# Value products of head group 0's narrow steps in twos, and a split last expert unit, in an eight-core attention and mixture-of-experts kernel

### What is the reference?

```python
x = x + attention(layernorm(x), W_qkv, W_proj)     # causal softmax, 16 heads, spectrally scaled weights
x = x + moe(layernorm(x))                          # 8 experts, top 2, and a shared expert of width 512
x = x + x_ * softplus(x_ @ W1.T + b1) * bc         # x_ = layernorm(x), bc = sum((x_ @ W2.T + b2) * (x_ @ W3.T + b3))
x = x + moe(layernorm(x))                          # the same weights again

def moe(x):
    scores = softmax(x @ gate_w.T + gate_b)
    top_w, top_i = top_k(scores, 2)
    gate = sum(one_hot(top_i, 8) * top_w[..., None], axis=1)
    outs = [(silu(x @ w1[e].T + b1[e]) * (x @ w3[e].T + b3[e])) @ w2[e].T + b2[e] for e in range(8)]
    return einsum('etd,te->td', outs, gate) + (silu(x @ ws1.T + bs1) * (x @ ws3.T + bs3)) @ ws2.T + bs2
```

### What does the change do?

Steps 8 to 15 of head group 0 are treated as those of group 3: `halved(k)` steps share a `pr` buffer in twos (an even step in the upper or lower half of it, by `shift`), and their value products are issued in the odd step for two steps, k-3 and k-2, where before each step issued those of k-2. `prob_turn`, `prob_place` and `prob_free` count the buffers anew. Groups 1 and 2 stay as they are. For the last expert unit (u = 39) the two token tiles go to two different PSUM banks, tile 0 to the unit's own and tile 1 to that of unit 38, after unit 38 has been added (`s_acc`); tile 0 has a signal of its own (`s_y0`), its addition too (`s_acc0`), and each tile of the last half is stored by a DMA of its own.

```diff
--- before.py
+++ after.py
@@ -181,27 +181,34 @@
     return lo <= QB * j < hi
 
 
+def halved(k):
+
+    return k >= LAST0 or (joined(k) and STEPS[k][0] == 0)
+
+
+def prob_turn(k):
+
+    return sum(not halved(i) or i % 2 == 0 for i in range(k + 1)) - 1
+
+
 def prob_place(k):
 
-    if k < LAST0:
-        return k % PRING, 0
-    t = k - LAST0
-    return t // 2 % PRING, t % 2 * HALF - STEPS[k][2]
+    _, j, _, hi = STEPS[k]
+    return prob_turn(k) % PRING, j % 2 * HALF - (hi - HALF) if halved(k) else 0
 
 
 def prob_free(k):
 
-    if k < LAST0:
-        return k - PRING + 1
-    t = k - LAST0
-    return LAST0 - PRING + t // 2 + 1 if t < 2 * PRING else k - 2 * PRING + 1
+    j = STEPS[k][1]
+    return max(i + 1 for i in range(k) if prob_place(i)[0] == prob_place(k)[0] and prob_turn(i) < prob_turn(k)
+               and (not halved(i) or not halved(k) or (STEPS[i][1] - j) % 2 == 0))
 
 
 def values_behind(k):
 
-    if k < LAST0:
-        return [k - LAG] if k >= LAG else []
-    return [k - LAG - 1, k - LAG] if (k - LAST0) % 2 else []
+    if k >= NSTEP or halved(k):
+        return [k - LAG - 1, k - LAG] if k % 2 else []
+    return [k - LAG] if k >= LAG else []
 
 
 def masks_through(k):
@@ -483,7 +490,7 @@
             sem(n) for n in ("s_upa", "s_upb", "s_silu", "s_h", "s_hhi", "s_hlo", "s_y", "s_acc"))
         s_dp, s_dz, s_dbc, s_dab, s_de, s_dl, s_dr, s_dx = (
             sem(n) for n in ("s_dp", "s_dz", "s_dbc", "s_dab", "s_de", "s_dl", "s_dr", "s_dx"))
-        s_out = sem("s_out")
+        s_out, s_y0, s_acc0 = sem("s_out"), sem("s_y0"), sem("s_acc0")
         s_b2z, s_b2, s_b2h, s_b2l, s_gth = (sem(n) for n in ("s_b2z", "s_b2", "s_b2h", "s_b2l", "s_gth"))
 
         block = ctx.enter_context(nc.Block())
@@ -509,6 +516,10 @@
                 t = x if SEQ[n] == "q" else xs[xs_of[n]]
                 return [t[:, i, :] for i in range(TPC)]
             return [x[:, HT * half_of[n] + i, :] for i in range(HT)]
+
+        def down_ps(u, t):
+
+            return py[(u + (t if u == NU - 1 else 0)) % 2][:, t * D:(t + 1) * D]
 
         @block.sync
         def _(sp):
@@ -649,11 +660,15 @@
             for e in range(7, NE):
                 load_expert(e)
 
-            for c in range(2):
-                sp.wait_ge(s_acc, (2 + c) * NE + NE)
-                sp.dma_start(out[c * HALF:(c + 1) * HALF, :].rearrange("(t p) d -> p t d", p=P),
-                             x[:, c * HT:(c + 1) * HT, :]).then_inc(s_out, 16)
-            sp.wait_ge(s_out, 32)
+            sp.wait_ge(s_acc, NU - NE)
+            sp.dma_start(out[0:HALF, :].rearrange("(t p) d -> p t d", p=P), x[:, 0:HT, :]).then_inc(s_out, 16)
+            for t in range(HT, QT):
+                if t == HT:
+                    sp.wait_ge(s_acc0, 1)
+                else:
+                    sp.wait_ge(s_acc, NU)
+                sp.dma_start(out[t * P:(t + 1) * P, :], x[:, t, :]).then_inc(s_out, 16)
+            sp.wait_ge(s_out, 3 * 16)
 
         @block.gpsimd
         def _(pool):
@@ -1218,7 +1233,7 @@
                     lhs = vt[:, j, VW * (HPG * g + h):VW * (HPG * g + h) + 32]
                     rows = slice(32 * h, 32 * h + 32)
                     if g < NG - 1:
-                        mm = pe.matmul(po[rows, w0:CH], lhs, pr[i][:, h, w0:CH], start=(j == 0), stop=(j == KT - 1))
+                        mm = pe.matmul(po[rows, w0:CH], lhs, pr[i][:, h, w0 + shift:CH + shift], start=(j == 0), stop=(j == KT - 1))
                     else:
                         to = po_b if lo == 0 else po
                         mm = pe.matmul(to[rows, w0 - lo:HALF], lhs, pr[i][:, h, w0 + shift:end + shift],
@@ -1378,12 +1393,17 @@
                     pe.wait_ge(s_b2l, 1)
                 for t in range(HT):
                     ts = slice(t * P, (t + 1) * P)
-                    o = py[u % 2][:, t * D:(t + 1) * D]
+                    o = down_ps(u, t)
+                    if u == NU - 1 and t == 1:
+
+                        pe.wait_ge(s_acc, u)
                     if e == EXP:
                         pe.matmul(o, gate_t[ph % 2][0:BROWS, ts], b2[0:BROWS, :], start=True, stop=False)
                     for kk in range(KC):
                         mm = three(o, hh[u % HRING][0][:, kk, ts], hh[u % HRING][1][:, kk, ts], whi[e][:, 2, kk, :], wlo[e][:, 2, kk, :],
                                    kk == 0 and e != EXP, kk == KC - 1)
+                    if u == NU - 1 and t == 0:
+                        mm.then_inc(s_y0, 1)
                 mm.then_inc(s_y, 1)
 
 
@@ -1674,13 +1694,18 @@
 
             def add_expert(u):
                 ph, e = divmod(u, NE)
-                dve.wait_ge(s_y, u + 1)
+                if u < NU - 1:
+                    dve.wait_ge(s_y, u + 1)
                 dve.wait_ge(s_gate, ph + 1)
                 if u > 0:
                     dve.wait_ge(s_acc, u)
                 for t in range(HT):
                     xs_ = x[:, HT * (ph % 2) + t, :]
-                    i = dve.scalar_tensor_tensor(xs_, py[u % 2][:, t * D:(t + 1) * D], gate[ph % 2][:, t, e:e + 1], xs_, ALU.mult, ALU.add)
+                    if u == NU - 1:
+                        dve.wait_ge(s_y if t else s_y0, NU if t else 1)
+                    i = dve.scalar_tensor_tensor(xs_, down_ps(u, t), gate[ph % 2][:, t, e:e + 1], xs_, ALU.mult, ALU.add)
+                    if u == NU - 1 and t == 0:
+                        i.then_inc(s_acc0, 1)
                 i.then_inc(s_acc, 1)
 
             def gate_inputs(c):
```

### Where does the old version spend its time?

One profiled execution on the slowest core, in us unless ns is written; L12 is line 12 of the kernel. 1 busy time (PEld: TensorE's weight loads), 2 busy tenths in 40 slices (PEclk: granted clock), 3 DMA queues, 4 the chain that ended last, 5 costly groups with the idle time before them and its releaser, 6 DMA issues.

```text
span 386.8 us, 7587 instructions; the slowest of 8 cores (385.6 to 386.8 us)
## 1 busy us (share of the span) xinstructions
PE 372.3 (96%) x2816; PEld 299.9 (78%) x2818; DVE 271.3 (70%) x643; ACT 221.6 (57%) x397; POOL 163.5 (42%) x242
## 2 busy tenths in 40 slices
PE   6898999999999999998999999999999999999996
PEld 6677655555555565465598999999999999999996
DVE  5885756988898898654358786668947688475443
ACT  1685554477677778778856744456345464443331
POOL 4659932434324624640358690140442314322231
PEclk9999999999999999999999999999999999999999
DMA  7859688299220002040083000000000000000000
GB/s 183 252 197 256 189 168 150 72 225 244 59 80 19 3 7 77 3 164 2 3 200 143 2 2 1 2 0 2 3 1 2 2 0 2 3 27 2 0 3 27
DMA packets 12416, 26.80 MB, mean 69 GB/s; under 512 B 3181, under 2 KB 5080, under 8 KB 11992
## 3 DMA queue, kind: packets, MB, share of 16 engines
q1 hardware_dynamic: 11494, 25.71, 25.0%
q10 hardware_dynamic: 886, 0.61, 0.7%
HBM read 20.09 MB, written 5.78 MB: 67 GB/s over the span
## 4 chain that ended last, share of the span: by engine, by line
PE 80%; DVE 9%; ACT 5%; issue 2%; DMA 2%; POOL 1%; ACTq 0%; DVEq 0%; POOLq 0%
PE ps L1054 10%; PE ps L1055 10%; PE ps L1056 10%; PE bank L1177 8%; PE bank L1221 6%; PE bank L1054 6%; PE bank L1055 6%; PE bank L1056 5%; PE ps L1197 5%; DVE part L1508 4%; PE ps L1200 3%; PE bank L1224 2%; ACT pr L959 2%; DMA x<-xq_in 2%; PE ps L1121 1%
## 5 line engine op out<-in xcount | busy, mean ns | idle before, releaser
L1054 PE MATMUL ps<-xtf,whi 128*128 128x256 f32 x320 | 91.2, 285 | 1.0 <-DVE hf L1763 1.0
L1055 PE MATMUL ps<-xtf,whi 128*128 128x256 f32 x320 | 90.5, 283 | 0.0
L1056 PE MATMUL ps<-xtf,w_lo 128*128 128x256 f32 x320 | 90.5, 283 | 0.0
L811 POOL TENSOR_TENSOR hh<-hf,hh 128x512 fp32r<-128x512 f32 x30 | 39.4, 1313 | 103.8 <-ACT hh L1030 103.8
L1030 ACT ACTIVATE hh<-hf 128x512 fp32r<-128x512 f32 x40 | 25.3, 633 | 65.6 <-DVE hf L1763 65.5
L1054 PEld LDWEIGHTS ps<-xtf,whi 128*128 128x128 f32 x320 | 61.2, 191 | 1.8 <-POOL w_lo L689 1.0
L1177 PE MATMUL bank<-kp,qp 97*128 97x512 f32 x144 | 59.1, 435 | 2.4 <-DVE part L1508 1.1
L1055 PEld LDWEIGHTS ps<-xtf,whi 128*128 128x128 f32 x320 | 61.2, 191 | 0.0
L1056 PEld LDWEIGHTS ps<-xtf,w_lo 128*128 128x128 f32 x320 | 61.2, 191 | 0.0
L1763 DVE SCALAR_TENSOR_TENSOR hf<-ps,b,sil 128x256 f32<-128x256 f32 x80 | 35.0, 478 | 33.9 <-PE ps L1056 20.8
L1508 DVE TENSOR_REDUCE part<-bank 128x1 f32<-128x512 f32 x84 | 53.2, 684 | 6.6 <-PE bank L1177 6.2
(11 more groups left out here) (234 smaller groups left out, 715.3 us busy)
## 6 DMA issues: line engine op xcount, KB each, us to landing
w_raw<-wffn_in SPq DMA_DIRECT2D x10, 768.0 KB, 7.6
k_split<-kst SPq DMA_DIRECT2D x8, 512.0 KB, 4.9
kp<-k_split SPq DMA_DIRECT2D x6, 512.0 KB, 15.0
xs<-xk_in SPq DMA_DIRECT2D x3, 512.0 KB, 11.3
qp<-q_split SPq DMA_DIRECT2D x24, 64.0 KB, 4.5
kp<-k_split SPq DMA_DIRECT2D x12, 128.0 KB, 5.2
kp<-k_split SPq DMA_DIRECT2D x3, 384.0 KB, 9.6
q_split<-kst SPq DMA_DIRECT2D x2, 512.0 KB, 3.7
```

The source lines that it names most:

```text
L811: pool.tensor_tensor(hh[u % HRING][1][:, :, :], hf[u % 2][:, :, :], hh[u % HRING][0][:, :, :].bitcast(f32), ALU.subtract).then_inc(s_hlo, 1)
L1054: pe.matmul(out_ap, lh, rh, start=start, stop=False)
L1055: pe.matmul(out_ap, lh, rl, start=False, stop=False)
L1056: return pe.matmul(out_ap, ll, rh, start=False, stop=stop)
```

### What were the times without the change?

| what | value |
|---|---|
| median of 3 runs (lowest to highest) | 389.78 us (388.85 to 391.01) |
| profiled execution, its time / its span | 388.56 us / 386.8 us |
| spans of the 8 cores | 385.6 to 386.8 us, granted TensorE clock 0.996 to 1.0 |
| busy PE / DVE / ACT / POOL | 96% / 70% / 57% / 42% |
| chain that ended last, by engine | PE 80%, DVE 9%, ACT 5%, issue 2%, DMA 2%, POOL 1% |
| group 0, steps 8 to 15 | 92.8 to 104.1 us |
| chain from 105.78 us on | DVE part L1508 x5, 3.17 us |

### What was expected?

It took TensorE and VectorE as nearly saturated in attention, the narrow-step chain staying on TensorE and then passing to VectorE. Joins 0.9 us plus store 0.2 us made 1.1 us faster: 388.7 us, between 387.1 and 390.2.

### Faster or slower?

The edit hardly moved the run time (-0.37%).

The changed kernel takes 387.78 us (median of 20 runs, 386.81 at the lowest) against 389.15 us before (20 runs). The ratio is 0.9963, with a 95% interval of 0.9949 to 0.9977: 1.44 us faster, between 0.9 and 2.0. The ratio leaves out slow runs, in which one die had a lower clock (one of the 20 of the changed kernel, with 420.92 us), and is not the quotient of the two medians, which lie 1.37 us apart.

A forecast was written before the change was run, and what follows sets the result against it.

The forecast's parts named there:

- The sum: Whole kernel: 0.9 us from group 0's joined value blocks plus 0.2 us from the last store, 1.1 us or 0.3% faster.
- What a join is worth: Group 0's narrow steps: each of four joins saves 0.14 us in the blocks and 0.20 us per return, 0.34 us.
- How much of it stays: Group 0's narrow steps: of four joins' 1.36 us, 0.9 us remains, since VectorE works almost without gap until about 100 us.
- the early joins: First joined value-block pairs among group 0's steps 6 to 13: claimed only to move TensorE's wait; no separate size.
- the late ones: Later joined pairs among group 0's steps 6 to 13: claimed to start the saturated run of maxima sooner; no separate size.
- The tail up to the last addition: Last unit: token tile 1 waits for its bank, ends about 0.35 us later, eating nearly all of half of 0.88 us.
- The store: End of the span: a last store of half the size, within 2.6 us from issue to end, saves 0.2 us.
- The other side: Group 0: bunched maxima lose 0.3 us in each of four pairs, no tail gain, 391.0 us; no chance of its own.

### Why was the prediction right in its sum, and wrong in two of its terms?

**The main cause of the measured gain, 1.44 us (0.9 to 2.0).** Two independent parts add up to 1.19 us by the traces. Joining value blocks in the narrow steps of group 0 shortens the stretch from the first joined score product to the copy of group 0's output from 15.80 to 15.08 us on every core, and does so with the tail left as before. Storing the last two token tiles by a DMA each shortens the way from the last addition to the end of the span from 2.61 to 2.17 us (medians of the cores); with one store of 256 KB put back, and all else of the change kept, it is 2.61 again. The third part, 0.03 us, is the way to the last addition. The work in between, from the copy of group 1's output to GpSimd's last result, is the same within the scatter of the cores (241.2 to 241.6 us on most). The rest of the 1.44, a quarter of a microsecond, is inside the interval and is put down to nothing.

**The sum: right, in part by luck.** 1.1 us was forecast and the traces have 1.19, but the joins gave 0.18 us less than their term and the store 0.24 more; that the two misses nearly cancel is luck. The time was forecast as 388.7 us from 389.78 before, the median of three runs. Over 20 runs before takes 389.15, and 0.6 of the 0.9 us by which the forecast lies above 387.78 is this.

**What a join is worth: right.** The prediction took 0.14 us for two value blocks issued as one and 0.20 us for a return to the full-width products that falls away, 0.34 us for each of four joins. In the kernel after, the pairs of 320 and 288 columns, 256 and 224, and 128 and 96 hold the chain for 1.16, 0.95 and 0.52 us; alone they held it for 1.30, 1.09 and 0.66. That is 0.14 each time. With one DMA issue on ScalarE put in another place (the next paragraph) the whole stretch was 1.13 us shorter than before, so the four joins can give that much. The Trainium skill's page "TensorEngine Tiling (Array Packing)", under Key Properties, says that changing the tiling mode drains TensorE. The traces agree in that each change between the full-width score products and the 32-column value products that falls away, there and back, is worth 0.34 us here; that it is a drain they do not show.

**How much of it stays: 0.9 forecast, 0.72 measured, and the reason was half wrong.** The prediction let VectorE take 0.46 us, all from the early joins: it held that these only move a wait, and that the late ones pay. With only the two late joins left in, the stretch was 15.54 us: they give 0.26 us of their 0.68, and the early two, by the difference, 0.46 of theirs. VectorE takes about 0.23 us by the chain, seen as two maximum products that hold it for 0.30 and 0.38 us where 0.23 is usual; no run took this wait away. The larger loss, 0.41 us, is a wait that the prediction did not see. Before, each step had its own value block between its scores and the next, and ScalarE had time in step 12 to copy the row maxima, to issue their DMA (0.52 us on its own queue) and to make the exp of step 13 (done at 102.34 us) before the scores of step 15 needed its bank (102.85 us). Now the scores of steps 14 and 15 come one behind the other after a single pair of value blocks, and those of step 15 need the bank that the exp of step 13 empties. That exp started 0.8 us sooner once the DMA issue was moved behind it, and the stretch went from 15.08 to 14.67 us. So the main step that failed is this: the prediction asked which engine is busy (VectorE), and not which engine has something in its order ahead of the exp that the closer scores now wait for.

**The tail up to the last addition: right.** The prediction said that tile 1's matmuls would wait until unit 38 is added, would end about 0.35 us later for it, and that this eats nearly all of the one addition saved behind them. Measured, the way from GpSimd's last result to the end of the last addition went from 2.66 to 2.63 us; with tile 1 in a bank that nothing uses it was 2.26 us. The wait thus costs 0.37 us, and two banks and two signals alone give 0.03.

**The store: 0.2 forecast, 0.44 measured.** The prediction named the right thing, a last store of half the size, and undersized it. The landing takes 1.7 us with 128 KB (1.72 to 1.90 over the cores) and 2.2 us with 256 KB (2.17 to 2.20), which was to be had only by halving a transfer; the trace of before has no x_out store of half the size to read it from. The Trainium skill's page "DMA: Bandwidth & Descriptors", under Anatomy of one DMA, has a fit for transfers issued by GpSimd: 2.0 us and the bytes over 436 GB/s. By it 128 KB fewer would be an estimated 0.30 us less. This store is issued by SyncE and the trace has 0.44, so here the measurement decides.

**The other side.** The strongest way to a slower kernel that the prediction named was that maxima would come in bunches and stall the ring of three banks by 0.3 us in each pair. They do bunch, but with the DMA issue out of the way the cost is 0.08 and 0.15 us, in two places. VectorE's queue of maxima behind the narrow steps, 3.17 us in the chain before, is 3.85 us now: the chain passes to it one maximum sooner, so it is the longer, which takes nothing from the gain, as the output copy at its end comes 0.72 us sooner.

### What carries over to other kernels?

When short steps are grouped, look at each producer in the group for anything in its program order ahead of the result that is now needed sooner, DMA issues too: one issue of 0.52 us on ScalarE cost 0.41 us here, and moving it behind the next exp gave that back. Where a last result is split to overlap its parts, split the store as well: the store gave 0.44 us, the banks and signals without it 0.03, and a really free bank another 0.37 up to the last addition, of which 0.30 is left at the end of the span (medians 4.80 and 4.50 us). Gains of this size are read between marks in the program on every core (0.01 to 0.04 us of scatter in the narrow steps; 0.18 in the split store), not from medians of runs, whose interval was over 1 us wide.

### What was not expected of the hardware?

The eight cores reach the narrow steps up to 2.4 us apart (91.91 to 94.29 us in the profiled execution after), and that decides which core is the slowest. Core 5 was late for two reasons. The first is its first load of x, whose landing opens its chain of waits (start us, us, what):

```profile
0.79 6.09 DMA x<-xq_in
...
11.79 0.43 PE ps L1091 x2
```

The first transposes thus began at 10.70 us, and on core 0 at 9.26. The second is the clock: for those transposes it was half, 1.2 and not 2.4 GHz, after TensorE had been idle for 2.39 us (windows of core 5: us, busy time of PE, PEld, DVE, ACT and POOL, granted clock, DMA share, GB/s):

```profile
10.70:14.00 3.30, 3.30 (x16) 3.30 (x17) 2.02 (x10) 1.38 (x4) 2.52 (x3) 0.50 0.98 347
```

Core 0 had idled for 2.24 us ahead of the same transposes and kept its clock, and two of them held its chain for 0.22 us, not 0.43:

```profile
10.70:14.00 3.30, 3.02 (x17) 1.97 (x15) 2.50 (x8) 2.17 (x4) 2.60 (x4) 1.00 0.87 279
```

At ScalarE's copy behind the transposes core 5 was 2.92 us late (13.96 against 11.04), 1.44 by the load and 1.48 at the lower clock; 0.55 of it was taken back by the first joined score product. That is a scatter about twice as large as the gain, on work that the change does not touch.
